# Splitting the context straight from PSUM and splitting x and weights one slot ahead

**Trace summary.** The page is one execution under the profiler, slowest core; times in us unless marked ns, Lnnn a source line. Parts: engine busy times, 40 slices in busy tenths (PEclk is TensorE's granted clock), DMA queues, the critical chain, the costliest instruction groups (busy, mean ns, idle before and its releaser), DMA issues.

```text
span 2969.0 us, 59765 instructions
## 1 busy us (share of the span) xinstructions
PE 2718.6 (92%) x18176; PEld 1704.7 (57%) x18176; DVE 2161.0 (73%) x3444; ACT 1728.6 (58%) x3030; POOL 1079.7 (36%) x1534
## 2 busy tenths in 40 slices
PE   5999989999999999999999999999999999999644
PEld 4554455665666556665656566666566655555444
DVE  3555556787778868886788778778788877777555
ACT  2666656665666656665666656666566666666211
POOL 1222223343334433443444334334333443333232
PEclk9999999999999999999999999999999999999766
DMA  8344334443444444444444434444444443333110
GB/s 216 92 111 107 99 97 128 126 120 102 133 122 114 114 124 116 124 116 120 113 118 127 127 105 116 129 126 113 108 133 123 116 109 106 97 96 87 47 43 20
DMA packets 378705, 329.56 MB, mean 111 GB/s; under 512 B 47712, under 2 KB 326368, under 8 KB 378336
## 3 DMA queue, kind: packets, MB, share of 16 engines
q1 hardware_dynamic: 302688, 284.69, 35.8%
q10 hardware_dynamic: 75776, 41.95, 5.2%
HBM read 108.41 MB, written 75.50 MB: 62 GB/s over the span
## 4 chain that ended last, share of the span: by engine, by line
PE 65%; DMA 10%; DVE 7%; SPq 7%; issue 6%; POOL 4%; ACT 1%; POOLq 0%; DVEq 0%; ACTq 0%
PE context L1147 23%; PE score L1137 18%; PE side L1114 16%; DMA v_pair<-v_scr 6%; PE side L1083 5%; PE context L1083 3%; DVE neg_max L844 2%; DMA w_lo<-w_lo 2%; SPq L354 2%; SPq L383 2%; POOL k_lo_last L483 2%; POOL w_lo L483 1%; SPq L382 1%; DVE mix L887 1%; DMA v_scr<-v_out 1%
## 5 line engine op out<-in xcount | busy, mean ns | idle before, releaser
L654 ACT ACTIVATE e_ring<-score,neg_max 128x1024 f32<-128x1024 f32 x1024 | 1137.7, 1113 | 874.9 <-DVE neg_max L844 862.6
L844 DVE TENSOR_REDUCE neg_max<-score 128x1 f32<-128x1024 f32 x1024 | 1216.3, 1215 | 453.8 <-PE score L1137 447.6
L1147 PE MATMUL context<-e_ring,v_scaled 128*64 128x512 f32 x4096 | 953.7, 608 | 18.2 <-POOL v_scaled L515 18.2
L1147 PEld LDWEIGHTS context<-e_ring,v_scaled 128*64 128x64 f32 x4096 | 275.6, 138 | 565.4 <-issue 473.1
L515 POOL TENSOR_TENSOR v_scaled<-v_pair,e_inv 128x128 f32<-128x128 f32 x512 | 201.6, 399 | 874.7 <-DVE e_inv L848 674.4
L1114 PE MATMUL side<-xt_hi,w_hi 64*128 64x512 f32 x1024 | 301.2, 411 | 63.9 <-DMA w_lo<-w_lo 24.1
L1114 PE MATMUL side<-xt_lo,w_hi 64*128 64x512 f32 x1024 | 293.9, 399 | 0.0
L1114 PE MATMUL side<-xt_hi,w_lo 64*128 64x512 f32 x1024 | 293.6, 398 | 0.0
L641 ACT ACTIVATE qk_f<-side,qk_bias 128x512 f32<-128x512 f32 x256 | 175.3, 685 | 136.7 <-PE side L1114 116.7
L1137 PE MATMUL score<-q_hi,k_hi_first 64*128 64x512 f32 x512 | 227.8, 445 | 16.9 <-ACT e_ring L654 15.1
L1137 PE MATMUL score<-q_hi,k_x_hi_first 64*128 64x512 f32 x512 | 228.3, 446 | 1.2 <-ACT e_ring L654 0.7
(11 more groups left out here) (177 smaller groups left out, 6607.1 us busy)
## 6 DMA issues: line engine op xcount, KB each, us to landing
v_pair<-v_scr SPq DMA_DIRECT2D x64, 512.0 KB, 5.1
c_scr<-c_out ACTq DMA_DIRECT2D x64, 512.0 KB, 4.6
c_lo<-c_scr SPq DMA_DIRECT2D x60, 512.0 KB, 3.8
v_scr<-v_out SPq DMA_DIRECT2D x112, 256.0 KB, 2.3
w_hi<-w_hi SPq DMA_DIRECT2D x128, 160.0 KB, 2.6
w_lo<-w_lo SPq DMA_DIRECT2D x128, 160.0 KB, 2.7
w_raw<-in_wqk SPq DMA_DIRECT2D x128, 128.0 KB, 3.3
k_x_hi_first<-k_hi_first SPq DMA_DIRECT2D x128, 128.0 KB, 2.4
```

The source lines that it names most:

```text
L654: act.activation(e_ring[:, (2 * kt + h) % (2 * E_KEYS), :], score[h][:, :], ACT.Exp, bias=neg_max[:, kt % 2, h:h + 1], accum_out=e_sum[:, ...
L844: dve.reduce_max(neg_max[:, kt % 2, h:h + 1], score[h][:, :], AX.X, negate=True).then_inc(max_done, 1)
L1147: mm = pe.matmul(context[head_rows(h), halves(c)], v_scaled[:, kt % E_KEYS, head_rows(h)], e_ring[:, (2 * kt + h) % (2 * E_KEYS), halves(c ...
```

**Starting point.**

| what | value |
|---|---|
| median of 3 runs | 2970.85 us |
| profiled execution | 2971.09 us, span 2969.0 us |
| PE busy | 2718.6 us (92%) |
| DVE busy | 2161.0 us (73%) |
| ACT busy | 1728.6 us (58%) |
| POOL busy | 1079.7 us (36%) |
| DMA | 329.56 MB, mean 111 GB/s |
| PE busy in 1400 to 1800 us | 388.00 us, granted clock 0.99 |
| PE busy in 2810 to 2890 us (drain) | 34.26 us, granted clock 0.67 |
| DVE busy in 2810 to 2890 us (drain) | 45.62 us |

**Reference program.**

```python
def attn(x):
    q, k, v = (einsum('bsd,hpd->bhsp', x, w) + b for w, b in ((q_w, q_b), (k_w, k_b), (v_w, v_b)))
    scores = einsum('bhqp,bhkp->bhqk', q, k) / sqrt(64)
    a = softmax(scores, axis=2)             # over the queries
    ctx = einsum('bhqk,bhkp->bqhp', a, v)
    return ctx.reshape(B, S, H * P) @ l_w.T + l_b

def ffn(x):                                 # x_prev: the row before, zero for the first
    xr = mu_r * x + (1 - mu_r) * x_prev
    xk = mu_k * x + (1 - mu_k) * x_prev
    return sigmoid(xr @ W_r.T) * (square(relu(xk @ W_k.T)) @ W_v.T)

x = x + layernorm(attn(layernorm(x)))
x = x + layernorm(ffn(layernorm(x)))
```

**Change tried.** The context is split while it is in PSUM: ScalarE writes the high part, VectorE subtracts it from PSUM for the low part, and both are stored and later loaded, so the split after the load is gone. The hi and lo tensors of x, xn, q, k, w are joined, so that one DMA moves both parts. `in_split`, `high_w`, `split_w`, `move_w` and `move_xn` act one slot ahead. The output projection is cut in groups around the feed-forward of a slot. In the first batch (`thin`) some work is put later, and `first_v_out` has four buffers in place of two.

```diff
@@ sync @@
             def load_context(n, stored, at, odd=0):
...
-                sp.dma_start(context_parts(odd)[1].bitcast(F32), c_scr_tiles[n]).then_inc(c_in_dma, 16)
+                for part in (HI, LO):
+                    sp.dma_start(context_parts(odd)[part].bitcast(F32), c_scr_tiles[part][n]).then_inc(c_in_dma[odd], 16)
+            def store_low_context(i, b, p):
+                sp.wait_ge(c_low_done, i + 2)
+                sp.dma_start(c_low_scr[b, :, :, p, :].rearrange("t r c -> r t c"),
+                             c_out[:, LO, :].bitcast(F32).rearrange("r (t c) -> r t c", c=P)).then_inc(c_out_dma, 16)
             def move_w(n):
-                for part in (w_hi, w_lo):
-                    swap_rows(part[:, :, 1, :], part[:, :, 0, :], w_other_dma)
+                swap_rows(w[:, :, :, 1, :], w[:, :, :, 0, :], w_other_dma)
             def slot(s):
-                if s.qk:
-                    move_w(s.i + 1)
...
-                if s.pre:
-                    move_xn(s.i, s.r, s.xt_later, s.p % 4)
...
+                store_low_context(s.i, s.b, s.p)
+                if s.w:
+                    move_w(s.i + 2)
+                if s.xt:
+                    move_xn(s.i + 1, (s.p + 1) % PAIRS // 4, s.xt_filled, (s.p + 1) % 4)
@@ gpsimd @@
-            def split_context(n, odd=0):
-                low(c_lo, c_lo.bitcast(F32), c_hi).then_inc(c_lo_done, 1)
@@ scalar @@
-                act.activation(c_out[:, :], context[:, :], ACT.Copy).then_inc(c_out_done, 1)
+                act.activation(c_out[:, HI, :], context[:, :], ACT.Copy).then_inc(c_out_done, 1)
-            def high_context(n, odd):
-                act.activation(hi, raw_context.bitcast(F32), ACT.Copy).then_inc(c_hi_done, 1)
@@ vector @@
-            def post_high_context(n):
-                high(c_hi[:, :, :], c_lo[:, :, :].bitcast(F32)).then_inc(c_hi_done, 1)
+            def keep_low_context(i):
+                dve.wait_ge(c_out_done, i + 2)
+                low(c_out[:, LO, :], context[:, :], c_out[:, HI, :]).then_inc(c_low_done, 1)
             def slot(s):
...
                 max_ahead(s, 9, 0)
+                keep_low_context(s.i)
                 max_ahead(s, 9, 1)
+                if s.xt:
+                    in_split(s.i + 1)
@@ tensor @@
             def weighted(i, kt):
                 if kt == 0:
-                    pe.wait_ge(c_out_done, i + 1)
+                    pe.wait_ge(c_low_done, i + 1)
             def project_out(...):
-                pe.wait_ge(c_lo_done, n + 2)
+                pe.wait_ge(c_in_dma[odd], loaded)
             def fourth_side(s):
+                if s.xt:
+                    pe.wait_ge(f_done, f_at(s.i + 1, 3))
+                    transpose_xn(s.i + 1)
+                if s.out:
+                    project_out(AT_OUT, (s.i - 7) * 32, groups=(OUT if s.pre else OUT_LAST)[1])
                 if s.ffn:
-                    pe.wait_ge(c_out_done, s.i + 2)
+                    pe.wait_ge(c_low_done, s.i + 2)
                     feed_k(s.i - 10, AT_K)
                     feed_r(s.i - 10, AT_R)
                 if s.post:
                     transpose_y(s.i - 9, AT_Y)
-                if s.out and s.pre:
-                    project_out(s.i - 8, AT_OUT)
+                if s.out:
+                    project_out(AT_OUT, (s.i - 7) * 32, groups=(OUT if s.pre else OUT_LAST)[2])
...
-                if s.xt:
-                    transpose_xn(s.i + 1)
+                if s.xt:
+                    pe.wait_ge(xn_step, xn_at(s.i + 1, "low"))
                 if s.ffn:
                     feed_v(s.i - 10, AT_V)
```

More of the change, by code:

```diff
@@ L46, in attention_ffn_block @@
     v_scr_slots = v_scr.rearrange("b g p k c -> (b g) p k c")
-    c_scr_tiles = c_scr.rearrange("b t r g c -> (b t) r g c")
+    c_low_scr = nc.dram_tensor("c_low_scr", (B, KT, P, PAIRS, P), F32, kind="Internal").ap()
+    c_scr_tiles = [c.rearrange("b t r g c -> (b t) r g c") for c in (c_scr, c_low_scr)]
     out_tiles = out.rearrange("(n p) d -> n p d", p=P)
@@ L60, in attention_ffn_block @@
         ffn_hi, ffn_lo = sb("ffn_hi", [P, 3, DC, D], F32R), sb("ffn_lo", [P, 3, DC, D], F32R)
[L62 to L67, removed]
+        HI, LO = 0, 1
+        xt = sb("xt", [P, 2, 2, DC, 2, HALF], F32R)
+        q = sb("q", [P, 2, 2, 2, HALF], F32R)
+        k_own = [sb(f"k_own{c}", [P, 2, HALF], F32R) for c in range(2)]
+        k_moved = [sb(f"k_moved{c}", [P, 2, HALF], F32R) for c in range(2)]
         e_ring = sb("e_ring", [P, 2 * E_KEYS, S])
@@ L196, in attention_ffn_block @@
         V_ORDER = (1, 0)
+        FIRST_STEPS, LAST_STEPS = range(3 * DC), range(3 * DC, 6 * DC)
+        OUT, OUT_LAST = (None, range(4), range(4, PAIRS)), (range(3), range(3, 5), range(5, PAIRS))
         def f_at(n, u):
@@ L213, in attention_ffn_block, with __init__ @@
         class Slot:
[L216 to L219, removed]
+            def __init__(self, i, b, p, par, odd, depth=4, pre=True, xt=True, w=True, qk=True, more=True):
+                last = isinstance(p, int) and p == 7
+                self.i, self.b, self.p, self.par = i, b, p, par
+                self.xt_now = odd ^ last
+                self.xt_filled = odd if last else 1 - odd
                 self.b_next = b + 1 if last else b
                 self.opening = depth == 0 and not last
+                self.thin = depth == 0
                 self.pre, self.xt, self.w, self.qk, self.more = pre, xt, w, qk, more
@@ L227, in batch @@
             def batch(b, odd, depth=4, xt_last=True):
[L228 to L233, removed]
+                for p in range(PAIRS):
+                    slot(Slot(b * 8 + p, b, p, p % 2, odd, depth=depth, xt=p < 7 or xt_last))
             first_tiles()
             batch(0, 0, depth=0)
-            for p in range(KT):
-                slot(Slot(8 + p, 1, p, p % 2, 1, last=p == 7, high_rows=p >= 4, depth=min(p + 1, 4)))
+            for p in range(PAIRS):
+                slot(Slot(8 + p, 1, p, p % 2, 1, depth=min(p + 1, 4)))
             with fori(1, B // 2 - 1) as pair_of_batches:
@@ L273, in k_tile @@
         def k_tile(part, par, c):
-            return (k_last if c else k_first)[part][:, :]
+            return k_own[c][:, part, :]
         def q_tile(part, par, c):
-            return (q_hi if part == "hi" else q_lo)[:, par, c, :]
+            return q[:, part, par, c, :]
         def first_tile(t):
@@ L309, in context_parts @@
             if odd:
-                return [t[:, B % 2, 0, :, :].rearrange("p s (g c) -> p (s g) c", c=P) for t in (xt_hi, xt_lo)]
-            return c_hi[:, :, :], c_lo[:, :, :]
+                return [xt[:, B % 2, m, 0, :, :].rearrange("p s (g c) -> p (s g) c", c=P) for m in (HI, LO)]
+            return [c_in[:, m, :, :] for m in (HI, LO)]
         block = ctx.enter_context(nc.Block())
@@ L364, in move_xn @@
                 sp.sem_inc(sp_passed, 1)
[L365 to L370, removed]
+                for other in range(2):
+                    sp.dma_start(xt[head_rows(r), buf, :, :, other, bass.ts(t, P)].bitcast(F32),
+                                 xn[head_rows(r ^ other), :, :, 0, :].bitcast(F32)).then_inc(xt_dma, 16)
+                swap_rows(xn[:, :, :, 1, :], xn[:, :, :, 0, :], xn_other_dma)
             def load_v(i, par):
@@ L379, in move_k @@
                 sp.sem_inc(sp_passed, 1)
[L380 to L383, removed]
+                swap_rows(k_moved[c], k_own[c], k_dma[c])
             def load_context(n, stored, at, odd=0):
@@ L401, in first_tiles @@
                     sp.wait_ge(first_low, 4 * g + 4)
[L402 to L406, removed]
+                    split = first_split(4 * g)
+                    swap_rows(split[:, :, :, 1, :], split[:, :, :, 0, :], first_other_dma[g])
+                    for other in range(2):
+                        sp.dma_start(xt[head_rows(g), 0, :, :, other, :].bitcast(F32),
+                                     split[head_rows(g ^ other), :, :, 0, :].bitcast(F32)).then_inc(first_xt_dma, 16)
                     if g == 0:
@@ L419, in first_tiles @@
                 for d in first_v_dma:
-                    sp.wait_ge(d, 16 * KT // 2)
+                    sp.wait_ge(d, 16 * KT // 4)
                 load_v(0, 0)
+                move_w(1)
+                move_xn(0, 0, 1, 0)
             def slot(s):
-                if s.qk:
-                    move_w(s.i + 1)
                 if s.xt:
@@ L499, in split_w @@
                 pool.sem_inc(pool_passed, 1)
-                low(w_lo[:, :, 0, :], w_raw[:, :, :], w_hi[:, :, 0, :]).then_inc(w_lo_done, 1)
+                low(w[:, LO, :, 0, :], w_raw[:, :, :], w[:, HI, :, 0, :]).then_inc(w_lo_done, 1)
             def split_qk(n, par, u):
@@ L506, in split_qk @@
                 tile = q_tile if kind == "q" else k_tile
-                low(tile("lo", par, c), qk_f[:, :], tile("hi", par, c)).then_inc(lo_done, 1)
+                low(tile(LO, par, c), qk_f[:, :], tile(HI, par, c)).then_inc(lo_done, 1)
             def scale_v(i, par, kt):
```

(79 more changed lines are left out.)

132 lines of the change are left out of this document (55 added, 77 removed).

**Estimate beforehand.** TensorE was taken to bound the steady batches, a ring through all engines the drained slots; 2970.9 - 35 (steady) - 5 (first batch) - 45 (drain) + 8 (context-bank wait) = about 2894 us, range 2866 to 2928.

**After the run.** Faster: a run takes 2.3% less time than it did.

The changed kernel takes 2901.21 us, median of 4 runs (2898.91 to 2903.72), beside 2969.72 us before (2967.43 to 2975.26, 4 runs): a ratio of 0.9767, 95% interval 0.975 to 0.9784. The profiled execution took 2898.91 us with a span of 2896.7 us.

The account below looks back on a forecast made before the run.

Parts of the forecast that it names:

- the steady batches: Steady batches: moving split x and weights one slot ahead removes TensorE's waits of 22.7 and 16.7 us; 35 us won.
- the first batch: First batch: the same moves one slot ahead may give 5 us.
- the drain: Last, drained slots: GpSimd split and the projection behind it no longer delay the ring; 6 us a slot, 45 us in all.
- a new wait on the context bank: Slot ends: TensorE waits for VectorE's subtraction before reusing the bank; 0.15 us a slot lost, 8 us in all.
- The strongest way to the other side: Doubled context traffic delays v_pair, later maximum delays exponentials: 1.6 us over 60 slots, 96 us lost, 2982 us; slower, 0.07.
- the subtraction: Each slot's end: VectorE subtracts out of PSUM, estimated at 1.2 us, replacing a copy of as many elements.

**Why the total came out near the forecast, and two of its three terms did not.**

The forecast was 2894 us, in a range of 2866 to 2928; measured were 2901.21. Three terms were to make it up: the steady batches, the first batch and the drain. Only the drain came out; the other two missed by 45 us each, in opposite directions, and so the total looks better than its reasons: that it came out is luck.

**The main causes of the gain of 68.5 us are two: in the steady batches the split and moved x and weights reach TensorE before it needs them, as they are split and moved earlier (most of the 72.5 us won from slot 9 to slot 63), and in the drain the split of the context on GpSimd has left the ring of work that one drain slot hands to the next (43.3 us).** Against them, the first batch with what runs ahead of it lost 43.3 us. (These are parts of the two profiled spans, which differ by 72.3 us.) A slot is the work on one pair of heads; a batch has eight, and "boundary" is the last slot of a batch, whose projection is the first to need all x of the next.

- *Drain: the GpSimd split and the projection behind it stand in the ring; taking them out is worth 45 us.* Right in mechanism and size. The drain fell from 188.1 to 144.8 us. With a copy on ScalarE and a subtraction on GpSimd put back ahead of the eight projections, and nothing else, it took 191.8 us and the kernel 50 us more. A turn of the ring is 13 us now, 19 before, and VectorE's work has the largest part in it.
- *Steady batches: TensorE waits 22.7 us for moved x and 16.7 us for moved weights; 35 us of these are won, and 8 us lost to a new wait on the context bank.* That nets 27 us; it measured 72.5. The term was read from the waits alone. At each batch boundary TensorE waited about 5.7 us for x and then ran at a granted clock of 0.55 (1744.57 to 1749.76 us); the chain of waits of the kernel before, slot 39, shows

```profile
1741.65 0.61 SPq L367
...
1742.30 2.02 DMA xt_lo<-xn_lo
...
1744.57 5.19 PE side L1114 x24
1749.76 1.40 PE score L1137 x12
```

  where the same 24 matmuls of the next piece take 2.7 to 2.8 us. So a boundary slot cost 8 us above the 41.1 of a full one (48.9 here), not 5.7. There are six such slots, and a seventh in the first batch. In the window that was read four waits were put down to x; one of 6.6 us stood under "issue", and two boundaries lay outside it. This makes 47.7 us at the boundaries. The other 45 slots won 21.3 us.
- *That these waits go because the split x and weights come one slot earlier* is right, but the moves are the smaller part of it. Putting the moves of x and weights back to the slot's head gave back 28 us, all at the boundaries, and the weights' move alone 9 us or hardly that. Putting back also the place of the weights' split, on ScalarE and GpSimd, gave back another 83 us. The two make 111 us, more than the 72.5 us won, so they are not shares of the gain: with both put back the kernel is slower than before the change. SyncE's queue, which issues in order, waits for the weights' split with every move behind it. Its waits on it between 400 and 2400 us were 329.1 us before, 21.6 us with the split early and both moves back, 278.9 us with the split late again. In slot 39 the x parts were issued 15.7 us into the slot before, 15.9 us with split and moves back, 11.0 us with the moves back alone and 6.6 us in the changed kernel, and the slot took 48.9, 51.2, 47.2 and 41.1 us. The diff moves the weights' split by a few lines on each of the two engines; most of what makes it earlier is ScalarE's part, which ended 6.6 us into a slot before and 2.5 us now (medians), and GpSimd's place behind the scaled v added 1.2 us. The forecast counted on an earlier split but not on what it does for the moves behind it in the queue. The Trainium skill has the rule behind the queue, in "DMA: Bandwidth & Descriptors", section "Anatomy of one DMA — SWDGE (gpsimd) path": DMA engines do not wait on semaphores, the wait happens on the issuing sequencer before dispatch. The trace agrees: with the split late, a gap of 6.7 us in the queue stands ahead of the issue of the weights' move, and the x move behind it, whose own data was ready 5.2 us into the slot, was issued at 15.9 us, where it was 11.0 us with the split early.
- *The number of DMA issues, which fell by half for x, weights and k,* does nothing in that order: with both moves and the split put back and the issues doubled again the time was 3006.35 us beside 3007.91.
- *The first batch wins 5 us.* It lost 39.7 us in slots 1 to 8: the failed step. The forecast took its 5 us from the same waits, and put the special order of the first batch at nothing. In these slots that order puts the second half of a projection, the fourth split of q and k and the store of v behind the context copy. SyncE issues the next v_pair load only behind that store and the move of k, so it left 11.2 us after the start of the last context products where it had left after 5.6; TensorE waited 4 us for it in each slot, at most 2.1 us before, and in slot 2 its granted clock stood at 0.50 for 11.9 us where it was 5.1 us before (mean 0.86 and 0.92). With this order taken out the kernel took 2850.09 us, 46 us less than the changed kernel, and slots 1 to 8 took 328.0 us, 7 less than before, as slot 7 fell from 48.6 to 40.9 us: the 5 us were there, under the loss. With the order kept and only the v_pair load issued first it took 32 us less.
- *The strongest way to the other side was that v_pair comes late, by the doubled context traffic, and that the subtraction holds up the exponentials.* v_pair did come late, but in the first batch only and by its place in the queue; its landing took 5.1 us before and after, and in the other slots it was issued 0.5 us after the slot's start where it had been 1.7 us (medians), earlier, as forecast. The subtraction took 1.2 us as estimated. Steady slots of 41.1 us with TensorE busy in all of them leave it no room to cost anything there; in the first batch without its special order it stands in the chain, and the slots hold 41.0 us with it, no more than before. *A loss of 8 us from the wait on the context bank* has about the right size in the wrong place: it shows as 7.4 us in all, in eight slots of the last batch, and not as 0.15 us in each slot.

What stays open. With moves and split put back, the kernel is 39 us slower between slots 9 and 63 than the kernel before (boundaries 14.6, the 45 other slots 19.9). The traces point at the DMAs: the x parts were issued as late as before, but took 5.3 us from issue to landing, 2.0 to 2.5 us before (medians), and TensorE waited 6.9 to 8.5 us at a boundary in place of 4.3 to 6.6. Two loads of the context, 512 KB each, stand ahead of them in the queue where it was one, and each DMA of x is twice as large. With the DMAs halved in size again the x parts took 3.9 us and the total stayed, so the added context traffic is the likelier reason; it was not tried by itself. Nor was the x split put back, which VectorE now does one slot ahead as well: in slot 39 of the kernel before it ended 11.9 us into the slot, so no order of the queue could have issued x before that. How the 72.5 us fall to the splits, the moves, the regrouped projection and the loops written out is not shown. It was not tried either why slot 32 takes 47.3 us, 6 more than its neighbours (43.5 before, 44.0 to 48.7 in the other kernels). It is where the one loop over 16 slots goes back to its start, and TensorE's wait there, 4.5 us, is put down to "issue".

**What to carry to other kernels.**

A queue that issues in order is as late as its most-waited entry. Before moving a transfer ahead, read what the entries in front of it wait for, back to the engine and that engine's order: here ScalarE and GpSimd did a split of weights late in their own order, though the weights had been loaded in the slot before, and the one queue passed this on to every move. Ask the same of each reordering that looks local: the special order of the first batch cost 46 us, 32 of them because a load that needed none of it stood behind it.

A wait of TensorE is worth more than its own length when the clock falls after it. Price it by the length of the slot with and without it (8 us), not by the wait (5.7 us), and count the waits under "issue" too.

When a total agrees with a forecast, compare stage by stage before believing the reasons.

**What the runs showed of the hardware.**

The granted clock of stretches of 5 to 6 us in slots 1 to 3 and at the boundary lies between 0.50 and 1.00 of full speed, and it fell around waits of TensorE: behind the wait of 5.40 us at a boundary, 24 matmuls took 5.19 us where 2.8 is usual; behind the 3.95 us in the first batch, 16 context products took 5.03 us where 3.65 is usual, but behind only 1.21 us at the same place of the kernel before they took 5.74 us. The length of the last wait alone does not tell what the clock will cost. The Trainium skill, "TensorE: Matmul & The Clock Gate", section "What's actually happening", has two levels, 1.2 and 2.4 GHz. The trace agrees with stretches at 0.50 and at 1.00; those between them (0.86, 0.92) are means over a slot.

The changed kernel moves 67 MB more (329.56 to 397.20 MB, 111 to 137 GB/s on the mean). From issue to landing the store of the context's high part took 5.8 us where the whole context took 4.6, and the 512 KB load of v_pair 5.1 us in both. A move of both weight parts in one DMA of 320 KB took 5.9 us, where one of 160 KB took 2.6 or 2.7.
